# Separate, gapped tiles for the high and low parts of each parity

### What does this kernel compute?

```python
h = einsum('bct,bcd->bdt', x, weights[subjects]) + bias[subjects][:, :, None]
mean = jnp.mean(h, axis=-1, keepdims=True)
var = jnp.mean(jnp.square(h - mean), axis=-1, keepdims=True)
xn = (h - mean) * rsqrt(var + 1e-05) * ln_weight + ln_bias
out = einsum('bsk,ok->bso', xn, jnp.sign(weight))
x = x + out * jnp.max(jnp.abs(weight)) * gamma + beta
```

### What does the change do?

`hi` and `lo`, each one tile with both parities, become four tiles of one parity each, in the order high 0, low 0, high 1, low 1, with unused tiles of 64, 64 and 128 bytes per partition between and behind them. Some small constants and work tiles that stood ahead of them in SBUF are allocated behind them, and one behind them ahead. Which elements each instruction reads and writes is the same as before.

```diff
--- before.py
+++ after.py
@@ -68,10 +68,7 @@
         lnw_t = sb("lnw_t", [P, K])
         lnb_t = sb("lnb_t", [P, K])
         subj_id = sb("subj_id", [1, B], mybir.dt.int32)
-        fold = sb("fold", [P, P], f32r)
-        fold_row = sb("fold_row", [P, Q])
-        own_mean = sb("own_mean", [P, 2 * T // Q])
-        own_row = sb("own_row", [P, P // Q])
+        neg_half = sb("neg_half", [P, 1])
         ident = sb("ident", [P, P], bf16)
         w_max = sb("w_max", [P, K])
         w_max_row = sb("w_max_row", [P, 1])
@@ -87,17 +84,26 @@
         x_mean_neg = sb("x_mean_neg", [P, 2])
         h = sb("h", [P, 2, T])
         hw = sb("hw", [P, 2, T])
-        hi = sb("hi", [P, 2, T], f32r)
-        lo = sb("lo", [P, 2, T], f32r)
+        hi_0 = sb("hi_0", [P, T], f32r)
+        gap_0 = sb("gap_0", [P, 16])
+        lo_0 = sb("lo_0", [P, T], f32r)
+        gap_1 = sb("gap_1", [P, 16])
+        hi_1 = sb("hi_1", [P, T], f32r)
+        gap_2 = sb("gap_2", [P, 32])
+        lo_1 = sb("lo_1", [P, T], f32r)
+        hi, lo = (hi_0, hi_1), (lo_0, lo_1)
         sq = sb("sq", [P, T])
+        var_eps = sb("var_eps", [P, 2])
+        rstd = sb("rstd", [P, 2])
+        scaled = sb("scaled", [P, T])
+        ys = sb("ys", [P, 2, T])
+        fold = sb("fold", [P, P], f32r)
+        fold_row = sb("fold_row", [P, Q])
+        own_mean = sb("own_mean", [P, 2 * T // Q])
+        own_row = sb("own_row", [P, P // Q])
         sq_turn = sb("sq_turn", [P, T // Q])
         sq_split = sb("sq_split", [P, 2, 2, T // Q], f32r)
         var_own = sb("var_own", [P, 2 * T // Q])
-        var_eps = sb("var_eps", [P, 2])
-        rstd = sb("rstd", [P, 2])
-        neg_half = sb("neg_half", [P, 1])
-        scaled = sb("scaled", [P, T])
-        ys = sb("ys", [P, 2, T])
 
 
         big_ps = ps("big_ps", [P, 2, T])
@@ -219,7 +225,7 @@
 
                 if steady:
                     act.wait_ge(big_done, b)
-                nc.scalar.activation(hi[:, par, :], hw[:, par, :], ACT.Copy).then_inc(hi_done, 1)
+                nc.scalar.activation(hi[par][:], hw[:, par, :], ACT.Copy).then_inc(hi_done, 1)
 
             def scale_and_square(b, par, steady, first=False):
 
@@ -305,7 +311,7 @@
 
             def product_step(par, k, part, o):
 
-                return nc.tensor.matmul(big_ps[:, par, o:o + HALF], part[:, par, k * P:(k + 1) * P],
+                return nc.tensor.matmul(big_ps[:, par, o:o + HALF], part[par][:, k * P:(k + 1) * P],
                                         signT[:, k, o:o + HALF], start=(k == 0 and part is hi),
                                         stop=(k == K - 1 and part is lo))
 
@@ -400,7 +406,7 @@
                 dve.wait_ge(hi_done, b + 2)
                 if steady:
                     dve.wait_ge(big_done, b)
-                nc.vector.tensor_tensor(lo[:, par, :], hw[:, par, :], hi[:, par, :].bitcast(f32),
+                nc.vector.tensor_tensor(lo[par][:], hw[:, par, :], hi[par][:].bitcast(f32),
                                         ALU.subtract).then_inc(lo_done, 1)
 
             def sum_chunks(b, par, steady):
```

### What does the profiler show before the change?

The page is one execution under the profiler, slowest core; times in us unless marked ns, Lnnn a source line. Parts: engine busy times, 40 slices in busy tenths (PEclk is TensorE's granted clock), DMA queues, the critical chain, the costliest instruction groups (busy, mean ns, idle before and its releaser), DMA issues.

```text
span 1232.2 us, 20908 instructions
## 1 busy us (share of the span) xinstructions
PE 1214.8 (99%) x6368; PEld 1029.8 (84%) x6369; DVE 1000.3 (81%) x1311; ACT 902.0 (73%) x1802; POOL 186.5 (15%) x136
## 2 busy tenths in 40 slices
PE   6999999999999999999999999999999999999998
PEld 5788888888888888888888888888888888888886
DVE  7888788888878878888887887888888788788886
ACT  6677777777777777777777777777777777777773
POOL 0111111111111111111111111111111111111111
PEclk9999999999999999999999999999999999999999
DMA  7122332332332233233233233333323333332331
GB/s 273 69 103 103 124 114 102 117 122 102 104 133 103 102 125 113 102 117 121 102 105 133 102 102 126 112 102 117 121 102 106 132 102 102 125 113 102 118 121 68
DMA packets 41723, 140.65 MB, mean 114 GB/s; under 512 B 6385, under 2 KB 7410, under 8 KB 41714
## 3 DMA queue, kind: packets, MB, share of 16 engines
q1 hardware_dynamic: 39632, 140.53, 32.6%
q10 hardware_dynamic: 2082, 0.01, 0.1%
HBM read 73.41 MB, written 67.11 MB: 114 GB/s over the span
## 4 chain that ended last, share of the span: by engine, by line
PE 96%; DVE 2%; issue 1%; DMA 1%; ACT 1%; POOL 0%; SPq 0%; DVEq 0%
PE big_ps L308 77%; PE h_ps L278 18%; DMA w_rows<-in_L_ffn_weight 1%; DVE signT L433 0%; PE var_ps L288 0%; DVE h L387 0%; DVE lo L403 0%; DVE sq_turn L409 0%; DVE xs L395 0%; ACT hw L230 0%; ACT hi L222 0%; ACT w_sign L243 0%; DVE scaled L498 0%; DVE ys L376 0%; PE big_ps L330 0%
## 5 line engine op out<-in xcount | busy, mean ns | idle before, releaser
L308 PE MATMUL big_ps<-signT,hi 128*128 128x512 f32 x2064 | 661.1, 401 | 2.0 <-DVE signT L433 2.0
L308 PE MATMUL big_ps<-signT,lo 128*128 128x512 f32 x2064 | 648.7, 395 | 0.0
L308 PEld LDWEIGHTS big_ps<-signT,lo 128*128 128x128 f32 x2064 | 389.6, 189 | 91.8
L308 PEld LDWEIGHTS big_ps<-signT,hi 128*128 128x128 f32 x2064 | 380.2, 189 | 81.8 <-DVE signT L433 2.3
L230 ACT ACTIVATE hw<-h,lnw_t 128x128 f32<-128x128 f32 x1024 | 314.0, 389 | 133.3 <-DVE h L387 133.3
L572 POOL TENSOR_TENSOR rstd<-var_eps,neg_half 128x1 f32<-128x1 f32 x128 | 185.4, 1449 | 1003.0 <-DVE var_own L425 995.4
L403 DVE TENSOR_TENSOR lo<-hw,hi 128x1024 fp32r<-128x1024 f32 x129 | 158.1, 1226 | 151.0 <-ACT hi L222 151.0
L278 PEld LDWEIGHTS h_ps<-subj_w,xc 128*128 128x128 f32 x2048 | 249.7, 192 | 10.6
L207 ACT ACTIVATE x_copy<-xs 128x1024 f32<-128x1024 f32 x128 | 135.4, 1058 | 162.9 <-DMA xs<-in_x 162.9
L278 PE MATMUL h_ps<-subj_w,xc 128*128 x2048 | 250.4, 276 | 0.0
L387 DVE TENSOR_TENSOR h<-h_ps,bias_dev 128x1024 f32<-128x1024 f32 x128 | 156.8, 1225 | 46.2 <-PE h_ps L278 45.7
(11 more groups left out here) (33 smaller groups left out, 136.2 us busy)
## 6 DMA issues: line engine op xcount, KB each, us to landing
xs<-in_x SPq DMA_DIRECT2D x128, 512.0 KB, 4.0
out<-ys SPq DMA_DIRECT2D x127, 512.0 KB, 2.9
w_rows<-in_L_ffn_weight SPq DMA_DIRECT2D x8, 512.0 KB, 7.9
subj_w<-in_L_cond_weights SPq DMA_DIRECT2D x1, 512.0 KB, 12.7
bias_dev<-in_fside_8xS SPq DMA_DIRECT2D x1, 512.0 KB, 13.3
out_gain<-in_L_ffn_gamma SPq DMA_DIRECT2D x1, 512.0 KB, 8.7
out_shift<-in_L_ffn_beta SPq DMA_DIRECT2D x1, 512.0 KB, 9.5
out<-ys SPq DMA_DIRECT2D x2, 256.0 KB, 2.0
```

The source lines that it names most:

```text
L308: return nc.tensor.matmul(big_ps[:, par, o:o + HALF], part[:, par, k * P:(k + 1) * P], signT[:, k, o:o + HALF], start=(k == 0 and part is hi),
```

### What were the times without the change?

| | |
|---|---|
| median of 3 runs | 1232.96 us (1231.73 to 1233.41) |
| profiled execution | 1234.21 us, span 1232.2 us |
| TensorE busy | 1214.8 us, 99% of the span |
| weight loads busy (beside the matmuls) | 1029.8 us, 84% |
| VectorE, ScalarE, GpSimd busy | 1000.3, 902.0, 186.5 us |
| HBM | 114 GB/s over the span |

### Did it help?

The edit hardly moved the run time (-0.22%).

The changed kernel takes 1229.34 us (median of 8 runs, 1228.65 to 1232.17) against 1232.44 us of the kernel before in 8 runs beside it (1231.42 to 1233.48): ratio 0.9978, 95% interval 0.9968 to 0.9988. It is faster: by 3.1 us between the medians, by 0.22% by the ratio.

The account below looks back on a forecast made before the run. TensorE was taken to bound the kernel end to end. Of at most 78 us above streaming in the large product, the likeliest change was 4128 x 0 ns, giving 1233 us, range 1221 to 1247 us.

Parts of the forecast that it names:

- What bounds the kernel: Whole kernel: TensorE, busy 99% of the span at full granted clock; large product 77% of the chain, projection 18%.
- a fixed cost of changing weights: Large product: 19 ns a matmul above streaming is fixed, so 4128 x 0 ns changes; likeliest case, 1233 us.
- The prediction's own rival: Large product: weight and streamed reads meet by address distance; 21 us slower (chance slower 0.27) or, with better distances, 1212 us.
- a change of at most 0.2%: Whole kernel's time: stays within 0.2%, chance 0.48.
- high and low agreeing within 2 ns: Large product's matmuls: agreement at minimum and median, said to tell nothing of gaps of 64 and 128 bytes.
- the clock as full throughout: TensorE, end to end: busy 99% of the span at the full granted clock.

### Why was the prediction wrong?

**What bounds the kernel: right.** The prediction said that TensorE sets the time from end to end, that the change adds and removes no instruction, and that only the spacing of the large product's 4128 matmuls can move. After the change TensorE is busy 99% as before, the busy times of VectorE and ScalarE moved by 0.4 and 0.2 us, and the projection with the sum of squares kept its 1.81 us.

**The step that failed: that the time above streaming is a fixed cost of changing weights.** The prediction put 232 ns from one matmul to the next against an estimate of 213 ns for streaming 512 columns, took the 19 ns between them as most likely fixed, and summed to zero: 1233 us. They aren't fixed. They depend on the distance in SBUF between the weight tile and the sign matrix that is streamed against it. Distances here are bytes past a multiple of 512. The mean steps that stayed constant were 226.7 ns and 233.3 ns, so some 7 of the 19 ns moved with the distances tried, and at none of them did less than 13 ns stay, on the mean, above the estimate for streaming.

The measured outcome, 1229.34 us instead of 1232.44 (ratio 0.9978, interval 0.9968 to 0.9988), is this: a sample took 9.333 us with both weight tiles 384 bytes past a multiple of 512 from the sign matrix, and takes 9.309 us with high and low tile at 0 and 64, 9.311 us with 128 and 256; 128 samples x 0.023 us = 3.0 us. Three runs show that it is the distance. With the changed layout but all four tiles put back to 384 bytes by one unused tile the kernel took 1232.15 us (ratio 0.9993, interval 0.9984 to 1.0003), and its matmuls followed each other in the same repeating steps as before. With every tile moved by 64 bytes, all distances kept, it took 1229.62 us with the patterns of the change. With the four gapped tiles alone on the old placement, so that the distances between them are those of the change and the distances from the sign matrix are others, it took 1231.62 us, with a sample of 9.309 us at 384 and 448 bytes and of 9.344 us at 0 and 128.

**The prediction's own rival had the dependence, and its prices were off.** It named meetings of weight reads and streamed reads by their address distance as what could move the time, 21 us either way if half of the matmuls changed by 10 ns. The dependence is real, the mixture came out at a seventh of that. The prediction spoke of the gaps of 64 and 128 bytes alone and left out what the moved small tiles do to all four distances. The small total hides two larger ones. Moving the small tiles from in front of the weight tiles behind them changed the distance from 384 to 0 bytes: with the gaps taken out, all four tiles at 0, the kernel took 1215.82 us, against 1232.82 us of the kernel before beside it (ratio 0.9854, interval 0.9838 to 0.9870); by a sample's time of 9.193 us this step is worth 128 x 0.140 = 17.9 us. The gaps gave 128 x 0.117 = 14.9 us of these back. Part of this loss is the distances themselves: a sample with both tiles at 256 bytes took 9.164 us and at 0 9.193, but at 128 9.348 (9.365 and 9.332 in turn) and at 64 9.362. The other part is that high and low tile of one product have different distances: 0 with 64 took 9.309 us, where the mean of the two is 9.278, and 128 with 256 took 9.311, where it is 9.256. The figures for both tiles at 64, 128 and 256 bytes come from one run each.

**That the total moved so little is luck.** The time stayed within 4 us of the forecast 1233 because 17.9 us gained and 14.9 us lost nearly cancel, which the prediction didn't foresee. It is not a sign that the spacing is fixed. The prediction had given a change of at most 0.2% a chance of 0.48, and a gain above that 0.25.

**What the evidence allowed.** The prediction noted that the four old tiles stood a multiple of 4096 bytes from each other, so that high and low agreeing within 2 ns said nothing of other distances. But one thing in the old trace spoke against a fixed cost: the distance from start to start isn't 232 ns each time but repeats seven values from 228 to 241 ns (232 228 230 233 241 233 231), in each product alike. One fixed cost for each matmul would give one value. The mean of eleven pairs hid it.

**The memory's ports.** The runs show that what a matmul with its weight load takes depends on where the two operands lie against each other. The Trainium skill, SBUF — State Buffer, section "Who interferes with whom", gives TensorE two read ports, one for the streamed operand and one for weight loads, and calls them independent. Read as "the place of one operand doesn't matter to the other", that doesn't hold for these float32r matmuls: 226.7 ns against 233.3 ns from start to start, in the same execution, with both weight tiles at 256 or at 64 bytes. Here the measurement decides. That the two reads meet, and where in the chip, wasn't measured; only the dependence on the distance is shown. Nor does the distance alone fix the steps: with both tiles at 128 bytes two patterns came in turn. What picks one stays open.

**The start-up is noise beside this.** The two profiled spans, 1232.2 us before and 1226.9 after, differ by more than the medians. The kernel before waited 2.03 us for VectorE near 53 us and was then granted 0.83 of the clock over 10 us, and the changed one waited 1.44 us and kept its clock: 2.3 us of the 5.3 us between these two spans. The prediction took the clock as full throughout, by 40 slices in which these few microseconds don't show. It isn't the change: with all tiles moved by 64 bytes, the same distances, the wait was 2.2 us and the clock 0.83 again, and the median over the runs stayed at 1229.62 us. In the eight runs of the changed kernel itself the mean granted clock was 1.000 in four and 0.996 to 0.999 in the others.

### What carries over to other kernels?

Where back-to-back matmuls with a weight load each bound a kernel, look at the distances from start to start one by one: values that repeat in a pattern and differ by several ns say that something other than a fixed cost is at work, and the placement of the weight tile against the streamed tile is a thing to try. Give all weight tiles of one accumulation the same distance modulo 512 bytes, and try a few values with one unused tile in front. The same distance alone is no gain, as both tiles at 64 bytes were the dearest of all; here the spread was 9.164 to 9.362 us a sample, 2%. And a small tile that is moved in front of such tiles, or away from there, can change the time of matmuls that never touch it: here by 17.0 us between the medians.

### What did the runs show of the hardware?

- With float32r, 128 weight columns and 512 streamed columns at the full granted clock, the distance from start to start ran from 224 to 241 ns behind the first of a product, in patterns that changed with the distance of the operands modulo 512 bytes. Moving everything by 64 bytes left each mean step within 0.2 ns of the change's. With the weight tiles at 384 bytes in two layouts, which by the tile sizes differ by 512 bytes in the full distance, the same seven steps repeated.
- The distance doesn't fix the pattern alone: with both weight tiles at 128 bytes, products of 9.365 us (steps of 229 and 238 ns in turn) and of 9.332 us (the seven steps of 384) came in turn in one execution.
- Steady values of 226.7 ns (both tiles at 256 bytes; at 0 after ten matmuls) and 233.3 ns (both at 64) stand beside patterns of seven, eight and twelve steps; a steady pattern isn't always a fast one.
- The projection's matmuls didn't respond: with the sum of squares they took 1.81 to 1.82 us in every layout, though the change moved their weight tile against their streamed tile as well.
- In the eight traces, after start-up waits of 1.2 to 1.5 us of TensorE the granted clock from 50 to 60 us stayed 1.00, after waits of 1.8 to 2.2 us it was 0.83, which by the clock's share is worth 1.7 us.
- Not tried were distances of 192 and 320 bytes, steps finer than 64, a low tile's distance below the high one's, and equal distances of 256 in both parities, which by 9.164 us a sample would be 128 x 0.169 = 21.6 us less than before, an estimate.
